# Register loads of packed bytes and one evicting engine in a relational graph kernel

### Which function is being tuned?

```python
def rgcn_conv(x, src, dst, etype, W, root, bias):
    n, r = (x.shape[0], W.shape[0])
    msg = x[src]
    seg = dst * r + etype
    sums = jax.ops.segment_sum(msg, seg, num_segments=n * r)
    cnt = jax.ops.segment_sum(jnp.ones((src.shape[0],), dtype=x.dtype), seg, num_segments=n * r)
    h = (sums / jnp.maximum(cnt, 1.0)[:, None]).reshape(n, r, -1)
    return jnp.einsum('nrf,rfo->no', h, W) + x @ root + bias

src, dst = (edge_index[0], edge_index[1])
u = jax.nn.relu(rgcn_conv(x, src, dst, edge_type, W1, root1, b1))
u = jax.nn.relu(rgcn_conv(u, src, dst, edge_type, W2, root2, b2))
return rgcn_conv(u, src, dst, edge_type, W3, root3, b3)
```

### Which lines change?

The bucket numbers (`tile_bucket`) are kept as unsigned bytes, and a second table, `super_bytes`, holds the window numbers as bytes, eight to each turn of six steps. TensorE's queue reads words of four bytes and takes each number out by a shift and a mask: four words in place of sixteen in a turn of the message stage, two in place of six in a turn of the relational stage. ScalarE makes all four evictions of a turn, VectorE none; one semaphore, `a_taken`, takes the place of two, and VectorE's loop has only the picks, with no lead. Three small VectorE instructions that fill the byte table are added to the preparation.

```diff
-        tile_bucket = sb("tile_bucket", [1, 3, TA3], I32)
+        tile_bucket = sb("tile_bucket", [1, 3, TA3], U8)
         super_win = sb("super_win", [1, NS], I32)
+        super_bytes = sb("super_bytes", [1, -(-NS // RB), 8], U8)
...
-        bucket_of = tile_bucket[0:1, :, :].rearrange("p q t -> p (q t)")
+        bucket_words = tile_bucket[0:1, :, :].rearrange("p q t -> p (q t)").bitcast(I32)
+        window_words = super_bytes[0:1, :, :].rearrange("p q t -> p (q t)").bitcast(I32)
...
                 def store_msgs(g, b, n):
-                    done = S["a_taken_act"] if b % 4 else S["a_taken_dve"]
-                    sp.wait_ge(done, taken(l, b % 4, 2 * n + b // 4 + 1))
+                    sp.wait_ge(S["a_taken"], g + (l * AG + 1))
...
-                def take_rest(g, b, n):
-                    if b:
-                        act.wait_ge(S["a_made"], g + (l * AG + 1))
-                        wait_used(act, stored[b], 16 * n + stored_before(l, b))
-                        copy(a_out[:, b, :], ps[:, 2 + b, :]).then_inc(S["a_taken_act"], 1)
-
-                in_turns(act, AG, take_rest, 4)
+                def take_msgs(g, b, n):
+                    act.wait_ge(S["a_made"], g + (l * AG + 1))
+                    wait_used(act, stored[b], 16 * n + stored_before(l, b))
+                    copy(a_out[:, b, :], ps[:, 2 + b, :]).then_inc(S["a_taken"], 1)
+
+                in_turns(act, AG, take_msgs, 4)
...
+            def bytes_of(table, at, size, limit, why):
+
+                _, w = nc.values_load_multi_w_load_instructions(
+                    table[0:1, ds(at, size)], engines=[ET.PE], min_val=0, max_val=(1 << 31) - 1,
+                    skip_runtime_bounds_check_because=why)
+                return [((x >> (8 * k)) & 255).with_bounds(min_val=0, max_val=limit) for x in w for k in range(4)]
...
-                        many = BLK if isinstance(g, int) and g == AG - 1 else 4 * BLK
-                        buckets[:] = values(bucket_of, g * BLK, many, NW * R - 1, BUCKET)
+                        many = AG % 4 if isinstance(g, int) and g == AG - 1 else 4
+                        buckets[:] = bytes_of(bucket_words, g, many, NW * R - 1, BUCKET)
                     at = buckets[b * BLK:b * BLK + BLK]
                     pe.wait_ge(S["a_picked"], g + (l * AG + 1))
-                    wait_used(pe, S["a_taken_act"] if b else S["a_taken_dve"], taken(l, b, n))
+                    wait_used(pe, S["a_taken"], g + (l * AG - 3))
...
-                        many = min(RB, NS - s) if isinstance(s, int) else RB
-                        windows[:] = values(super_win, s, many, NW - 1, CLAMPED)
+                        windows[:] = bytes_of(window_words, 2 * n, 2, NW - 1, CLAMPED)
...
+                    then(v.memset(super_bytes[:, :, :], 0))
+                    for q0, rb in ((NS // RB * RB, RB), (NS, NS % RB)):
+                        q = q0 // RB if rb == RB else NS // RB
+                        at0 = 0 if rb == RB else NS // RB * RB
+                        rows0 = slice(0, q) if rb == RB else slice(q, q + 1)
+                        then(v.tensor_scalar(super_bytes[0:1, rows0, 0:rb],
+                                             ps[0:1, 4, at0:q0].rearrange("p (q t) -> p q t", t=rb), -1.0, None,
+                                             ALU.add))
...
-                def take_first(g, b, n):
-                    if b % 4 == 0:
-                        dve.wait_ge(S["a_made"], g + (l * AG + 1))
-                        wait_used(dve, stored[b % 4], 16 * (2 * n + b // 4) + stored_before(l, b % 4))
-                        v.tensor_copy(a_out[:, b % 4, :], ps[:, 2 + b % 4, :]).then_inc(S["a_taken_dve"], 1)
-
-                in_turns_led(dve, AG, pick_slots, take_first, 8, 3)
+                in_turns(dve, AG, pick_slots, 8)
```

More of the change, by code:

```diff
@@ L361, in gnn_resnorm @@
                  "n_taken n_stat bn_step stat_begun sd_made rstd_made h_made h_made_act h_turned h_copied "
-                 "y_made y_taken_act y_taken_dve a_picked a_made a_taken_dve a_taken_act "
+                 "y_made y_taken_act y_taken_dve a_picked a_made a_taken "
                  "b_picked b_squared b_picked_act b_used neg_made out_made out_in")
@@ L389, in b_gathered_before @@
             return 16 * l * -(-(NS - b) // RB)
-        def taken(l, b, n):
-            return l * QUADS + n if b == 0 else l * (AG - QUADS) + 3 * (n - 1) + b
         def column(picks, c):
@@ L1104, in _ @@
                 in_turns(pe, AG, make_msgs, 4)
-                pe.wait_ge(S["a_taken_act"], (l + 1) * (AG - QUADS))
-                pe.wait_ge(S["a_taken_dve"], (l + 1) * QUADS)
+                pe.wait_ge(S["a_taken"], (l + 1) * AG)
                 for w in range(NW):
```

### What did one profiled run look like?

One profiled execution on the slowest core, in us unless ns is written; L12 is line 12 of the kernel. 1 busy time (PEld: TensorE's weight loads), 2 busy tenths in 40 slices (PEclk: granted clock), 3 DMA queues, 4 the chain that ended last, 5 costly groups with the idle time before them and its releaser, 6 DMA issues.

```text
span 4693.6 us, 107364 instructions
## 1 busy us (share of the span) xinstructions
PE 3614.0 (77%) x27568; PEld 2900.4 (62%) x27569; DVE 3208.5 (68%) x8264; ACT 1801.6 (38%) x4389; POOL 2402.4 (51%) x2369
## 2 busy tenths in 40 slices
PE   3589888988976666666668778788778778777876
PEld 1546655656645555555545777775777776777775
DVE  8958777777877777777765665665665665665666
ACT  0015554544521111111113334664333665333665
POOL 2877777777227777777740002772001774000775
PEclk9559888988987778787878999999999999999999
DMA  1111111111023222222331776773776764677676
GB/s 44 37 47 52 48 51 47 47 49 45 8 59 79 75 77 78 76 77 76 79 43 59 214 214 196 203 205 102 214 213 201 203 203 123 191 215 211 194 204 173
DMA packets 675286, 555.19 MB, mean 118 GB/s; under 512 B 160663, under 2 KB 586837, under 8 KB 675230
## 3 DMA queue, kind: packets, MB, share of 16 engines
q0 software_dynamic: 111712, 277.47, 20.8%
q1 hardware_dynamic: 563518, 277.07, 20.6%
HBM read 309.23 MB, written 245.08 MB: 118 GB/s over the span
## 4 chain that ended last, share of the span: by engine, by line
PE 31%; POOL 23%; issue 22%; DVE 19%; DVEq 3%; DMA 1%; ACT 1%; POOLq 0%; ACTq 0%; SPq 0%
PE ps L831 16%; POOL slot_rows L640 12%; PE ps L834 12%; POOL y_sb L651 11%; DVE mid L1631 5%; DVE mid L1647 5%; DVE a_code L1627 2%; DVE iota_h L1627 2%; DVEq L1647 1%; DMA y_sb<-in_x_dram,idx_st 1%; DVE mid L1560 1%; DVEq L402 1%; DVE y_sb L1292 1%; DVE y_sb L1262 0%; PE ps L922 0%
## 5 line engine op out<-in xcount | busy, mean ns | idle before, releaser
L663 POOL DMA_INDIRECT mid<-msgs,block_idx x750 | 724.1, 965 | 1521.9 <-DMA msgs<-mid 1265.1
L831 PE MATMUL ps<-mid 128*128 128x128 f32 (+3 forms) x7668 | 1153.0, 295 | 192.2 <-DVE mid L1647 187.5
L675 ACT ACTIVATE mid<-ps 100x50 f32<-100x50 f32 (+3 forms) x1869 | 760.7, 420 | 1107.2 <-PE ps L834 646.6
L831 PEld LDWEIGHTS ps<-mid 128*128 128x128 f32 (+3 forms) x7668 | 830.7, 175 | 366.3 <-issue 320.3
L651 POOL DMA_INDIRECT y_sb<-in_x_dram,idx_st x808 | 791.9, 980 | 419.3 <-issue 249.6
L640 POOL DMA_INDIRECT slot_rows<-y_sb,row_st x784 | 868.1, 1107 | 264.5 <-issue 237.2
L834 PE MATMUL ps<-y_sb,mid 128*128 x6552 | 786.8, 278 | 229.6 <-DVE mid L1631 222.8
L834 PEld LDWEIGHTS ps<-y_sb,mid 128*128 128x128 f32 x6552 | 748.6, 192 | 269.6 <-issue 269.5
L1647 DVE TENSOR_SCALAR mid<-iota,slot_lo,slot_w 128x128 f32<-128x128 f32 x2250 | 654.4, 365 | 347.2 <-PE ps L831 325.2
L834 PE MATMUL ps<-y_sb 128*128 128x193 f32 x1616 | 441.2, 429 | 267.0 <-DVE mid L1560 186.7
L834 PEld LDWEIGHTS ps<-mid 100*128 100x128 f32 (+2 forms) x1884 | 354.7, 210 | 387.3 <-ACT mid L675 211.3
(11 more groups left out here) (250 smaller groups left out, 3469.4 us busy)
## 6 DMA issues: line engine op xcount, KB each, us to landing
msgs<-mid SPq DMA_DIRECT2D x819, 256.0 KB, 2.6
y_sb<-slot_rows SPq DMA_DIRECT2D x101, 268.0 KB, 3.0
y_sb<-in_edge_attr_dram SPq DMA_DIRECT2D x54, 256.0 KB
y_sb<-in_x_dram,idx_st POOLq DMA_INDIRECT x808, 2.5
slot_rows<-y_sb,row_st POOLq DMA_INDIRECT x784
mid<-msgs,block_idx POOLq DMA_INDIRECT x750, 3.7
y_sb<-in_edge_attr_dram SPq DMA_DIRECT2D x44, 224.0 KB
mid<-codes SPq DMA_DIRECT2D x204, 8.0 KB
```

What stands on the lines that cost most here:

```text
L663: nc.gpsimd.indirect_dma_start(out=rows[:, s % RB, :], out_offset=None, in_=msg_blocks, in_offset=bass.IndirectOffsetOnAxis(ap=block_idx[: ...
L675: return nc.scalar.activation(o, i, func, **kw)
L831: return nc.tensor.matmul(o, a, b, start=False, stop=False, skip_group_check=True)
```

### What were the times without the change?

| | kernel before |
|---|---|
| time, median of 3 | 4687.87 us |
| the profiled execution | 4695.39 us |
| its span | 4693.6 us |
| PE matmul, weight load | 3614.0 us (77%), 2900.4 us (62%) |
| VectorE (DVE) | 3208.5 us (68%) |
| GpSimd (POOL) | 2402.4 us (51%) |
| ScalarE (ACT) | 1801.6 us (38%) |
| mean granted TensorE clock | 0.892 |

### What was expected?

The message stage was taken as bound by PE's work plus the register load ahead of each turn. 4687.87 - 168 (shorter load) + 20 (allowance) - 5 (relational stage) = 4535 us, range 4500 to 4615.

### Faster or slower?

Slower: a run takes 6.3% more time than it did.

The changed kernel takes 4986.84 us (median of four, 4984.83 to 4989.09) against 4688.43 us before: a ratio of 1.0635, 95% interval 1.0617 to 1.0654. It is 298 us slower, where 153 us less were forecast.

What follows compares the result with a forecast made beforehand.

Steps and rivals of the forecast that it cites:

- The step that failed: PE's queue, message stage: added shifts and masks, 46 ns each, were taken as hidden behind matmuls of about 240 ns.
- Loading fewer words: Head of a message-stage turn: four words loaded take 0.81 us out of the gap, 168 us over 207 turns.
- The evictions: Message stage: VectorE's copy is off the path; ScalarE's four copies of 0.60 us stay under PE's 3.83 us a turn.
- The 20 us allowed: Message stage: 0.1 us a turn given back for a message buffer's copy, issue and landing and for shifts and masks.
- The relational stage: Stage seemingly paced by GpSimd's gathers, 965 ns each; its shorter register loads give perhaps 5 us.
- The way to a slower kernel that was named: Message stage: all 32 shifts and masks stand in the gap, 1.47 us against 0.81 saved, 4825 us; slower 0.08.

### Why was the prediction wrong?

The kernel became 6.4% slower because every bucket number that TensorE's matmuls use is now unpacked by register instructions in TensorE's own queue, and that queue, not the array, sets the pace of the message stage. Each turn of four groups gained 28 shifts and masks, 2.71 us, and lost 1.21 us of register load (1.62 to 0.41 us). The turn went from 4.95 to 6.42 us; over 207 turns that is 304 us, for 298 us measured.

- **The step that failed: shifts and masks were priced at 46 ns each and taken as hidden behind matmuls of about 240 ns.** The price was read from the duration of a record, that of an address instruction. What counts is the time until the queue takes its next instruction: 97 ns for a shift or mask that shows 36 ns. A number in the middle of a word needs a shift, a mask and an address, with the issue of its matmul 97 + 97 + 124 = about 318 ns at the least. Before the change the array did a matmul in 3.83 / 16 = 0.239 us. The unpacking is thus longer than the work it was to hide behind; a matmul takes 5.62 / 16 = 0.351 us in the changed kernel. With one mask a number added to the kernel before, and nothing else changed, each mask cost 95 ns of the queue and the kernel went from 4693.9 to 5077.35 us; about 84 us of that are register loads that grew longer.
- **This could have been read beforehand.** In the kernel before, the starts in PE's queue run from one instruction to the next with hardly a pause: an address step is 124 ns at the least and 129 on average, and the steps of load, addresses, waits and loop make up the turn of 4.95 us. A queue in that state hides nothing. The price stood there too: the line that computes the value of a wait (L1097) has four register instructions a turn that show 32 ns and take 94 ns on average to the next start. I saw that the load ended last, yet treated the rest of the queue as free.
- **A record's duration is not its price.** The Trainium skill's page Perfetto Trace Analysis, section "Sequencer-only Instruction (DRAIN, etc)", puts fetch and decode ahead of the window that the profiler reports, so an instruction holds the sequencer longer than its bar shows. The trace agrees that the bar is not the whole: 36 ns shown, 97 ns from start to start. How much of the rest is fetch and decode, no run here shows.
- **Loading fewer words: right in kind, low in size for the changed kernel.** 0.81 us a turn was forecast, from a layer's last group; measured are 1.21 us in the changed kernel, where the load shows 0.33 us in place of the 0.74 taken. A kernel that loads four words, unpacks nothing (three of four tiles take a wrong block, the amount of work is the same) and has ScalarE evict gained the 0.81 us. It took 4523.98 us, 139 us less than with sixteen words. That it lies close to the 4535 us forecast is partly luck: 139 us stand against the 168 forecast for the load, and 31 us, unforeseen, had come already with sixteen words and ScalarE's evictions. What sank the forecast is the unpacking: without it the kernel would have been faster, as forecast.
- **The evictions: right that they are off the path.** With sixteen words loaded again and ScalarE making all evictions, the kernel took 4662.64 us, 0.6% less than before. The 20 us allowed for the round of a message buffer (copy, store, landing) and the shifts and masks together were not needed for the round: in the faster kernel with four words, at a DMA share of 0.89, ScalarE waited for a store for 0.4 us in 250.
- **The relational stage: as forecast, next to nothing.** 5 us were forecast. From first to last gather the three layers take 324.5, 323.2 and 327.1 us after, against 325.4, 326.7 and 325.9 before, 3 us in all; in the two kernels with this byte table that unpack no bucket numbers it is 8 and 9 us.
- **The way to a slower kernel that was named** (all 32 shifts and masks paid in full at 46 ns, 4825 us) had the right kind of loss, with the wrong place and price. It put them in the gap ahead of a turn; the gap shrank from 1.09 to 0.80 us, and they stretched the matmuls' part of the turn from 3.83 to 5.62 us. At the measured 28 x 96.7 ns against 1.21 us, 207 turns cost 310 us, about 4998 us.

What stays open: why the kernel with sixteen words and ScalarE's evictions is 31 us faster than the one before. Its turn is 4.86 in place of 4.95 us, which covers about 18 us; from first to last gather it gains 8 us. Another 7 us lie ahead of the first load of bucket numbers (2537.7 against 2545.1 us), a part that differs by as much in the kernel before with the masks (2537.7 us), where it is unchanged. Why the turn is shorter no run separates.

### What carries over to other kernels?

Before hiding scalar work behind matmuls, sum the steps of the engine's own instruction queue from start to start, not the durations shown: if they make up the loop with hardly a pause, each added register instruction is paid in full (here 95 to 97 ns). In such a loop, packing numbers to save register loads pays only if unpacking needs fewer than about one register instruction for every 97 ns saved; here 1.21 us bought twelve, and 28 were needed. A releaser named by the profile ahead of a gap is a guess where a register load lies in that gap: three kernels here named VectorE's pick or ScalarE's copy there, and the gap closed to 0.3 us with a shorter load and no unpacking, all copies and picks left as they were.

### What did the runs show of the hardware beyond that?

A register load's time is not set by its words alone. Four words took 0.331 us (median) in the changed kernel, where the load begins as PE has run out of matmuls, and 0.645 us in the kernel without unpacking, where it begins while PE still works. In that kernel a layer's last load is a single word, and it took 0.63 to 0.66 us, as long as four. Sixteen words took 1.55 us before, 1.42 with ScalarE evicting (first layer), and 1.10 to 2.90 us in the kernel with the masks (its 0.48 us is a layer's last load, of four words). Whether PE still works does not decide it by itself: in the kernel with the masks it is the loads that begin after PE's last matmul that are long (median 2.59 us of 104), against 1.37 us (100 loads) where matmuls are still to come. What sets it was not tested.

In the kernel with the masks the granted clock of the message stage fell, which it did in no other. Its window of the first layer, and two turns of PE in the timeline:

```profile
2560.00:2990.00 430.00, 317.87 (x2013) 299.87 (x2014) 197.31 (x440) 112.26 (x188) 0.00 (x0) 0.82 0.51 153
```

```profile
2712.31 5.22 PE L834 MATMUL ps<-y_sb,mid 128*128 x32 [2.63 <-issue]
2718.68 4.43 PE L834 MATMUL ps<-y_sb,mid 128*128 x32 [1.16 <-DVE mid L1632]
```

The mean of 0.82 mixes the levels 2.4 and 1.2 GHz. Before the first of these turns PE stood for 2.63 us; the granted clock fell to 0.50 within that stand, at 2711.8 us, and was back at 1.00 at 2715.2 us. This turn took 5.22 us of PE's time; the next, after a stand of 1.16 us and all at 1.00, took 4.43 us. In the kernel before, PE stood 1.09 us a turn and the clock stayed at 1.00.
